# ScalarE copies the rough scores of both heads out of PSUM, where it copied head 1's: cross-attention and mixture of experts on one core

## The chip, the cores and the metric

The kernel runs on one core of one Trainium2 chip. The metric is the device time of one launch in microseconds (us), the median of several runs. The core has TensorE (PE; its weight loads are listed as PEld), VectorE (DVE), ScalarE (ACT), GpSimd (POOL) and SyncE (SP), which issues most DMAs.

## The reference

One transformer layer on x [1, 2048, 256] with a context [1, 1601, 192], 16 heads of 64, and 8 experts:

```python
q = (layernorm(x) @ Wq).reshape(B, Nq, 16, 64)
k = (context @ Wk).reshape(B, Nk, 16, 64)
v = (context @ Wv).reshape(B, Nk, 16, 64)
attn = softmax(einsum('bqhd,bkhd->bhqk', q, k) * 0.125)
x = x + einsum('bhqk,bkhd->bqhd', attn, v).reshape(B, Nq, 1024) @ Wo + bo
# then x = x + ffn(layernorm(x)): a router softmax, for each expert its 513 best
# tokens, gelu(tokens @ w1 + b1) @ w2 + b2, times the gate, added back at the tokens
```

## The kernel before

There are four phases: a prologue (transposes, weights split in high and low parts, values), the attention, its output projection, and the experts. The change lies in the attention.

**Pairs, units, slots.** The attention goes over 8 pairs of heads; head 0 of a pair lies in partitions 0 to 63, head 1 in 64 to 127. A pair has 4 units of 512 queries, a unit 13 slots, one for each tile of 128 keys. A slot is six score matmuls (three terms for each head), one exponential of 128x1024 on ScalarE (line 910), and the values matmuls (line 738), which run a group of slots behind. Slots are issued in groups, `GROUPS = ((0,), (1, 2), (3, 4), (5, 6), (7, 8), (9, 10), (11, 12))`: on TensorE a group is the rough job of its first slot, that slot's scores, then the second slot's scores with its rough job woven in (head 0, a score of head 1, a score of head 0, head 1), then the values of the group before, then small work. In the text "2.1" is unit 1 of pair 2.

**Rough jobs.** The softmax needs a bound on each query's scores before the exponentials, so each unit's scores are computed once roughly, one to two units ahead, in 13 jobs of both heads (`rough_job`: slot s does job (s + 4) % 13). Head 0's rough matmul writes one bank of `ps_m`, head 1's the other; VectorE takes the maxima (`rough_max`, line 94; job 12 has another shape, line 97). The matmul of the next job waits until its bank is free. For the kept jobs, `KEPT = (0, 2, 5, 7, 9, 11)`, which fall on the first slots of the groups (9, 11, 1, 3, 5, 7), ScalarE first copies head 1's bank to the SBUF tile `kept` (line 580), and VectorE reduces that; head 0 of the same job is reduced straight from PSUM.

**The order on each engine is written out by hand.**
- ScalarE, per group: the kept copy of the group's first slot, the group's exponentials, then what `copies` has for its last slot: `act_o` (line 759) at slot 0, `act_den` (764) at 4, `act_proj` (651, 653) at 2 and 8, `act_mrow` (608) at 10, and the steps of the key differences below.
- VectorE, per slot: the add of tiles 2 and 3 ahead of the rough job at slot 4, the rough job's two reductions, then an add of a tile (`DVE_TILES = (2, 3, 7, 11, 12)`, 128x1024, line 810, into `acc_d`), or `dve_proj` (661, 664, 668) at slots 3 and 9. The next unit's maximum is taken at slot 9.
- GpSimd: the other eight tiles' adds into `acc_p`, the join of both sums (746) once VectorE has added tile 12, the normalisation (789), and its share of the key differences.

**Key differences.** In units 1 and 2 (and the head of 3) the keys of the next pair are made in four blocks c. For each block GpSimd subtracts (`pool_diff`, line 679), ScalarE rounds the high half (`act_diff`, 685, placed by `DIFF_HI`), GpSimd makes the low half (`pool_diff_lo`, 691, placed by `DIFF_LO`; for block 1 at unit 1 after the add of tile 10 and the normalisation), and ScalarE keeps the block's tail (`act_keep`, 696, placed by `DIFF_KEEP`; for block 1 at unit 2, slot 0, behind `act_o`), which waits for `diff_lo_done`.

Of the kernel before, what the change touches and what calls it, by code (L numbers as in the profile page):

```python
# [6 lines left out]
ACT = mybir.ActivationFunctionType  # L7
# [64 lines left out]
MJOBS = 13  # L72
ROUGH_LEAD = 2
KEPT = (0, 2, 5, 7, 9, 11)


def rough_scores(S, G, pe, bank, b, hd, c, j):

    rows, q0 = rows_of(hd), c * S.QC
    if j < MJOBS - 1:  # L80
        t, k0 = q0 + (j // S.MF) * P, (j % S.MF) * S.MC
        last = pe.matmul(bank[:, 0:S.MC], G.q_hi[rows, t:t + P], G.k_hi[b][rows, k0:k0 + S.MC], start=True, stop=True)  # L82
    else:
        for i in range(S.QT):
            last = pe.matmul(bank[:, i * S.MT:(i + 1) * S.MT], G.q_hi[rows, q0 + i * P:q0 + (i + 1) * P],
                             G.k_hi[b][rows, S.NK - S.MT:S.NK], start=True, stop=True)
    last.then_inc(G.rough_ready[hd], 1)


def rough_max(S, G, dve, bank, hd, j, done=None):  # L90

    part = G.mx_part[:, hd * S.QT:(hd + 1) * S.QT, :]
    if j < MJOBS - 1:
        dve.tensor_reduce(part[:, j // S.MF, j % S.MF:j % S.MF + 1], bank[:, 0:S.MC], AX.X,  # L94
                          ALU.max).then_inc(done or G.rough_used[hd], 1)
    else:
        dve.tensor_reduce(part[:, :, S.MF], bank[:, 0:S.QT * S.MT].rearrange("p (t k) -> p t k", k=S.MT), AX.X,
                          ALU.max).then_inc(G.rough_used[hd], 1)
# [350 lines left out]
PROJ_PLACES = tuple((u, s) for u in range(UNITS) for s in (2, 8))  # L449
PROJ_BLOCKS = (("q", 3), ("k", 0), ("q", 0), ("k", 1), ("k", 2), ("k", 3), ("q", 1), ("q", 2))  # L450
DIFF_POOL = ((1, 0), (1, 5), (2, 0), (2, 5))
DIFF_HI = ((1, 4), (1, 10), (2, 4), (2, 12))
DIFF_LO = ((1, 2), (1, 6), (2, 2), (3, 0))
DIFF_KEEP = ((1, 8), (2, 0), (2, 8))
DEN_SLOT, MROW_SLOT = 4, 10
# [8 lines left out]
def wait_for(eng, s, count):  # L464

    if not (isinstance(count, int) and count <= 0):
        eng.wait_ge(s, count)
# [23 lines left out]
def phase_attention(nc, S, A, G, sem):  # L491
# [7 lines left out]
    with ExitStack() as ctx:  # L499
        def sb(name, shape, dt=F32):  # L500
            return ctx.enter_context(nc.sbuf_tensor(name, shape, dt))
# [17 lines left out]
        kept = sb("kept", [P, 2, S.MC])  # L519
# [4 lines left out]
        ps_m = ctx.enter_context(nc.psum_tensor("ps_m", [P, 2, QC], F32))  # L524
# [8 lines left out]
        rough_ready, rough_used = G.rough_ready, G.rough_used  # L533
# [4 lines left out]
        kept_made, kept_read = sem("kept_made"), sem("kept_read")  # L538
# [14 lines left out]
            pe.wait_ge(copied, count)  # L553


        def used_count(unit, j, hd):

            if hd == 0:
                return unit * MJOBS + j
            read = j - sum(k < j for k in KEPT)  # L560
            return MJOBS + (MJOBS - len(KEPT)) * (unit - 1) + read if not (isinstance(unit, int) and unit == 0) else j

        def pe_rough(pe, b, c, j, unit, heads=(0, 1)):
            for hd in heads:
                if hd and (j - 1) % MJOBS in KEPT:
                    pe.wait_ge(kept_made, kept_count((j - 1) % MJOBS, unit if j else unit - 1) + 1)
                else:
                    wait_for(pe, rough_used[hd], used_count(unit, j, hd))
                rough_scores(S, G, pe, ps_m[:, hd, :], b, hd, c, j)

        def kept_count(j, unit):

            return len(KEPT) * (unit - 1) + KEPT.index(j)

        def act_rough(act, j, unit, count):

            if j in KEPT:
                wait_for(act, kept_read, kept_count(j, unit) - 1)
                act.wait_ge(rough_ready[1], count + 1)
                act.activation(kept[:, KEPT.index(j) % 2, :], ps_m[:, 1, :], ACT.Copy).then_inc(kept_made, 1)  # L580

        def dve_rough(dve, j, unit, count):
            if j == 0:
                wait_for(dve, max_ready, unit)
            for hd in range(2):
                if hd and j in KEPT:
                    dve.wait_ge(kept_made, kept_count(j, unit) + 1)
                    rough_max(S, G, dve, kept[:, KEPT.index(j) % 2, :], hd, j, kept_read)
                else:
                    dve.wait_ge(rough_ready[hd], count + 1)  # L590
                    rough_max(S, G, dve, ps_m[:, hd, :], hd, j)

        def dve_max(dve, unit):

            for hd in range(2):
                dve.wait_ge(rough_used[hd], used_count(unit, MJOBS, hd))
            wait_for(dve, kept_read, len(KEPT) * unit)
            wait_for(dve, maxt_ready, unit)
            dve.tensor_reduce(mx[:], G.mx_part[:], AX.X, ALU.max).then_inc(max_ready, 1)

# [19 lines left out]
        def proj_count(p, n):  # L620

            return PROJ_JOBS * p + n - 1
# [23 lines left out]
        def act_proj(act, n, b, count):  # L646

            is_q, c = block_of(n)
            act.wait_ge(proj_ready, count + 1)
            if is_q:  # L650
                act.activation(q_hi[:, c * QC:(c + 1) * QC], ps_x[:], ACT.Copy).then_inc(stage_hi, 1)
            else:
                act.activation(k_hi[b][:, c * KC:(c + 1) * KC], ps_x[:, 0:KC], ACT.Copy).then_inc(stage_hi, 1)
# [27 lines left out]
        def act_diff(act, c, b, p):  # L681

            cols, to = diff_cols(c)
            act.wait_ge(diff_done, UNITS * p + c + 1)
            act.activation(d_hi[b][:, to], kw[:, cols], ACT.Copy).then_inc(diff_hi_done, 1)
# [127 lines left out]
        def pe_pair(pe, p, b, first=False, last=False):  # L813

            def rough(u, s, heads=(0, 1)):
                job = rough_job(u, s, last)
                if job:
                    j, ahead = job
                    other = u + ahead >= UNITS
                    c = (u + ahead) % UNITS  # L820
                    n = {("q", 0): PROJ_BLOCKS.index(("k", 2))}.get(("q", c), PROJ_BLOCKS.index(("q", c)))
                    made = p if other or n == 0 else p - 1
                    if j == 0 and not (first and not other):
                        pe.wait_ge(stage_lo, proj_count(made, n) + 1)
                    if j == S.MF - 1 and c == 0 and other:
                        pe.wait_ge(stage_lo, proj_count(made, PROJ_BLOCKS.index(("k", 3))) + 1)
                    pe_rough(pe, 1 - b if other else b, (u + ahead) % UNITS, j, p * UNITS + u + ahead, heads)
# [68 lines left out]
        def act_pair(act, p, b, first=False, last=False):  # L896
# [16 lines left out]
            def copies(u, s):  # L913
# [7 lines left out]
                if (u, s) in PROJ_PLACES and proj_here(PROJ_PLACES.index((u, s)), first, last):  # L921
                    n = PROJ_PLACES.index((u, s))
                    act_proj(act, n, 1 - b, proj_count(p, n))
                if (u, s) in DIFF_HI and not last:
                    act_diff(act, DIFF_HI.index((u, s)), 1 - b, p)
                if s == MROW_SLOT and not (last and u == UNITS - 1):
                    act_mrow(act, unit + 1)

            def rough(u, s):
                job = rough_job(u, s, last)  # L930
                if job:
                    j, ahead = job
                    act_rough(act, j, p * UNITS + u + ahead, (p * UNITS + u + ahead) * MJOBS + j)
# [126 lines left out]
        with nc.Block() as block:  # L1060
# [12 lines left out]
            @block.tensor  # L1073
            def _(pe):
                pe_maxt(pe, 0)
                for j in range(MAHEAD):
                    pe_rough(pe, 0, 1, j, 1)
                all_pairs(pe, pe_pair)
                for g in range(SLOTS - LAG, SLOTS):
                    pe_pv(pe, g, (NP - 1) * SLOTS + g, NP * UNITS - 1, NP - 1, 1)  # L1080

            @block.scalar
            def _(act):
                act_mrow(act, 0)
                for j in range(MAHEAD):
                    act_rough(act, j, 1, MJOBS + j)
                all_pairs(act, act_pair)
                act_o(act, NP * UNITS - 1)

            @block.vector  # L1090
            def _(dve):
                dve_max(dve, 0)
                for j in range(MAHEAD):
                    dve_rough(dve, j, 1, MJOBS + j)
                all_pairs(dve, dve_pair)
                add_tile(dve, ND - 1, UNITS - 1, NP * UNITS - 1, NP * SLOTS - KT, dve=True)
# [893 lines left out]
```

## Time and profile before

| what | value |
|---|---|
| median of 3 runs | 1433.66 us (1431.53 to 1433.77) |
| the profiled execution | 1441.22 us, its span 1439.4 us |
| busy share of the span, PE / DVE / ACT / POOL | 91% / 71% / 55% / 63% |
| between 300 and 600 us (attention), PE / DVE / ACT / POOL busy | 296.93 / 234.11 / 186.06 / 232.27 us |
| granted TensorE clock, whole span / 300 to 600 us | 0.958 / 1.00 |

The profile comes from one execution. Busy time is the union of an engine's instructions; the ends of matmuls are modelled, so that TensorE is often shown as busy right up to a start that in truth had to wait. Starts are the surer thing to compare. "L82" is line 82 of the kernel.

### The profile page before, as it was taken

The numbers are of one execution on the slowest core, as the hardware profiler recorded it, in microseconds if no ns is written. First come the engines' busy times: TensorE is split into PE (matmuls) and PEld (weight loads), VectorE is DVE, ScalarE is ACT, GpSimd is POOL, SyncE is SP. The second block draws the span as 40 slices with busy tenths as digits, with TensorE's granted clock in tenths as the row PEclk, the third lists the DMA queues.
The fourth block names the chain that finished last, engine by engine and source line by source line (L and its number), as shares of the span: only waits on it lengthen the run. The fifth ranks groups of instructions, "written<-read, shape, count | busy, mean of one in ns | idle before, by whom it ended". The sixth has DMA issues, their size and how long they took to land. (4 is left out here: it accounts for less than half of the span.)

```text
span 1439.4 us, 25028 instructions
## 1 busy us (share of the span) xinstructions
PE 1314.9 (91%) x8354; PEld 830.2 (58%) x8354; DVE 1028.2 (71%) x1677; ACT 792.8 (55%) x1073; POOL 901.0 (63%) x459
## 2 busy tenths in 40 slices
PE   4889999999999999999999999999989715999995
PEld 3645555455555555555555555555439715999995
DVE  6567777777777778777777877877796574665552
ACT  2326666566666566666566666666554113656652
POOL 3306887786788688778768877868783003345453
PEclk8889999999999999999999999999999856999998
DMA  8260001001000100100010010011306232444422
GB/s 250 109 202 1 16 23 54 24 16 54 17 23 18 62 16 16 54 24 16 25 54 16 16 62 16 23 45 67 114 30 220 62 117 92 119 127 106 97 39 24
DMA packets 75492, 88.81 MB, mean 62 GB/s; under 512 B 10443, under 2 KB 55532, under 8 KB 75372
## 3 DMA queue, kind: packets, MB, share of 16 engines
q1 hardware_dynamic: 68588, 78.32, 16.6%
q0 software_dynamic: 6784, 8.94, 3.8%
q8 instruction: 69, 1.13, 0.3%
q14 instruction: 51, 0.42, 0.1%
HBM read 58.98 MB, written 27.99 MB: 60 GB/s over the span
## 5 line engine op out<-in xcount | busy, mean ns | idle before, releaser
L810 POOL TENSOR_TENSOR acc_p<-acc_p,x_in 128x1024 f32<-128x1024 f32 x192 | 489.6, 2550 | 129.1 <-ACT x_in L910 123.0
L94 DVE TENSOR_REDUCE mx_part<-ps_m 128x1 f32<-128x512 f32 x558 | 366.9, 685 | 184.1 <-PE ps_m L82 182.3
L910 ACT ACTIVATE x_in<-ps_s 128x1024 f32<-128x1024 f32 x384 | 379.4, 1023 | 98.8 <-PE ps_s L726 74.0
L738 PE MATMUL ps_o<-x_in,v 128*64 128x512 f32 x1664 | 406.2, 606 | 0.0
L715 PE MATMUL ps_s<-q,k 64*128 64x512 f32 x2496 | 384.3, 395 | 0.9 <-ACT x_in L910 0.9
L715 PEld LDWEIGHTS ps_s<-q,k 64*128 64x128 f32 x2496 | 273.3, 185 | 43.4 <-ACT x_in L910 6.6
L82 PE MATMUL ps_m<-k,q 64*128 64x512 f32 x744 | 217.8, 457 | 14.8 <-ACT kept L580 6.1
L738 PEld LDWEIGHTS ps_o<-x_in,v 128*64 128x64 f32 x1664 | 99.5, 136 | 179.6 <-issue 142.2
L82 PEld LDWEIGHTS ps_m<-k,q 64*128 64x128 f32 x744 | 102.1, 185 | 153.8 <-issue 98.0
L810 DVE TENSOR_TENSOR acc_d<-acc_d,x_in 128x1024 f32<-128x1024 f32 x96 | 167.7, 1747 | 5.9 <-ACT x_in L910 5.5
L94 DVE TENSOR_REDUCE mx_part<-kept 128x1 f32<-128x512 f32 x186 | 127.6, 686 | 24.8 <-ACT kept L580 22.8
L580 ACT ACTIVATE kept<-ps_m 128x512 f32<-128x512 f32 x186 | 110.8, 596 | 52.6 <-PE ps_m L82 50.5
L1505 POOL DMA_INDIRECT xg<-table,idx_g x40 | 45.9, 1146 | 134.5 <-DVE idx_g L1495 124.8
L746 POOL TENSOR_TENSOR acc_p<-acc_p,acc_d 128x1024 f32<-128x1024 f32 x32 | 77.5, 2422 | 76.4 <-DVE acc_d L810 75.0
L810 POOL TENSOR_TENSOR acc_p<-x_in 128x1024 f32<-128x1024 f32 x32 | 77.5, 2421 | 50.3 <-ACT x_in L910 50.3
L1573 DVE TENSOR_TENSOR h_lo<-h_f,h_hi 128x516 fp32r<-128x516 f32 x64 | 44.6, 696 | 67.7 <-ACT h_hi L1566 64.2
L1644 POOL DMA_INDIRECT out<-y_sb,idx_s x40 | 66.1, 1652 | 30.7 <-DVE y_sb L1636 20.6
L1556 PE MATMUL ps_h<-xgt_hi,w_hi 128*128 128x258 f32 x256 | 76.8, 300 | 5.5 <-ACT h_f L1563 5.5
L1556 PE MATMUL ps_h<-xgt_lo,w_hi 128*128 128x258 f32 x256 | 73.2, 286 | 0.0
L1556 PE MATMUL ps_h<-xgt_hi,w_lo 128*128 128x258 f32 x256 | 73.0, 285 | 0.0
L1563 ACT ACTIVATE h_f<-ps_h,b_t 128x516 f32<-128x516 f32 x64 | 44.2, 690 | 36.4 <-PE ps_h L1556 30.6
L1556 PEld LDWEIGHTS ps_h<-xgt_hi,w_hi 128*128 128x128 f32 x256 | 49.1, 192 | 7.8 <-ACT h_f L1563 7.6
(246 smaller groups left out, 1963.6 us busy)
## 6 DMA issues: line engine op xcount, KB each, us to landing
w_in<-in_w SPq DMA_DIRECT2D x16, 1024.0 KB, 5.0
v_st<-rec_scr SPq DMA_DIRECT2D x64, 128.0 KB, 2.9
o_scr<-v_st SPq DMA_DIRECT2D x32, 256.0 KB, 2.1
v_scr<-c_in SPq DMA_DIRECT2D x13, 512.0 KB, 2.6
v<-v_scr SPq DMA_DIRECT2D x8, 832.0 KB, 5.3
c<-o_scr SPq DMA_DIRECT2D x2, 1792.0 KB, 9.0
x_in<-in_x SPq DMA_DIRECT2D x4, 512.0 KB, 8.8
k<-o_scr SPq DMA_DIRECT2D x1, 2048.0 KB, 9.1
```

What stands on the lines that cost most here:

```text
L82: last = pe.matmul(bank[:, 0:S.MC], G.q_hi[rows, t:t + P], G.k_hi[b][rows, k0:k0 + S.MC], start=True, stop=True)
L94: dve.tensor_reduce(part[:, j // S.MF, j % S.MF:j % S.MF + 1], bank[:, 0:S.MC], AX.X, ALU.max).then_inc(done or G.rough_used[hd], 1)
L580: act.activation(kept[:, KEPT.index(j) % 2, :], ps_m[:, 1, :], ACT.Copy).then_inc(kept_made, 1)
L715: done = pe.matmul(ps_s[:, g % 2, hd * QC:(hd + 1) * QC], k[r, :], q[r, u * QC:(u + 1) * QC], start=(s < 2 and n == 0), stop=(s >= 2 and n ...
L738: last = pe.matmul(ps_o[hd * HP:hd * HP + DH, :], v[b][:, s, hd * DH:(hd + 1) * DH], probs[:, g % RING, hd * QC:(hd + 1) * QC], start=(s = ...
L746: pool.tensor_tensor(acc_p[:, u % 2, :], acc_p[:, u % 2, :], acc_d[:], ALU.add).then_inc(joined, 1)
L810: eng.tensor_tensor(acc, other, probs[:, (u * KT + t) % RING, :], ALU.add).then_inc(done, 1)
L910: act.activation(probs[:, g % RING, :], ps_s[:, g % 2, :], ACT.Exp, bias=G.pad_bias[:, 0:1] if s == KT - 1 else 0.0, scale=SCALE).then_inc ...
L1505: pool.indirect_dma_start(xg[b][:, j, :], None, G.table, bass.IndirectOffsetOnAxis(ap=idx_g[b][:, j:j + 1], axis=0)).then_inc(gathered[b], 16)
L1556: last = pe.matmul(ps_h[:, (h + 1) % 2, c, 0:HS], w[:, k, cols], x[:, k, c * HS:(c + 1) * HS], start=(n == 0), stop=(n == len(terms) - 1))
L1573: dve.tensor_tensor(h_lo[:, h, :], h_f[:, h % 2, :], raw(h_hi[:, h, :]), ALU.subtract).then_inc(h_lo_done, 1)
L1644: pool.indirect_dma_start(out[0], bass.IndirectOffsetOnAxis(ap=idx_s[b][0:n, j:j + 1], axis=0), y_sb[b][0:n, j, :], None, compute_op=ALU.a ...
```

## The change

For the six kept jobs ScalarE now copies both heads' banks, head 0's and then head 1's, each to its own half of `kept` (before, the two halves were used in turn by head 1's copies), and VectorE reduces both from there. The waits follow: TensorE's next rough matmul of either head waits for the copy of its bank, and a copy waits until VectorE has read the previous contents of its half. Besides, the rounding of the high half of block 1 moves from behind slot 10 to behind slot 12 of unit 1.

```diff
-DIFF_HI = ((1, 4), (1, 10), (2, 4), (2, 12))
+DIFF_HI = ((1, 4), (1, 12), (2, 4), (2, 12))
...
         def pe_rough(pe, b, c, j, unit, heads=(0, 1)):
             for hd in heads:
-                if hd and (j - 1) % MJOBS in KEPT:
-                    pe.wait_ge(kept_made, kept_count((j - 1) % MJOBS, unit if j else unit - 1) + 1)
+                if (j - 1) % MJOBS in KEPT:
+                    pe.wait_ge(kept_made, kept_count((j - 1) % MJOBS, unit if j else unit - 1) + hd + 1)
                 else:
-                    wait_for(pe, rough_used[hd], used_count(unit, j, hd))
+                    wait_for(pe, rough_used[hd], used_count(unit, j))
                 rough_scores(S, G, pe, ps_m[:, hd, :], b, hd, c, j)
...
         def act_rough(act, j, unit, count):
 
             if j in KEPT:
-                wait_for(act, kept_read, kept_count(j, unit) - 1)
-                act.wait_ge(rough_ready[1], count + 1)
-                act.activation(kept[:, KEPT.index(j) % 2, :], ps_m[:, 1, :], ACT.Copy).then_inc(kept_made, 1)
+                for hd in range(2):
+                    wait_for(act, kept_read, kept_count(j, unit) + hd - 1)
+                    act.wait_ge(rough_ready[hd], count + 1)
+                    act.activation(kept[:, hd, :], ps_m[:, hd, :], ACT.Copy).then_inc(kept_made, 1)
...
             for hd in range(2):
-                if hd and j in KEPT:
-                    dve.wait_ge(kept_made, kept_count(j, unit) + 1)
-                    rough_max(S, G, dve, kept[:, KEPT.index(j) % 2, :], hd, j, kept_read)
+                if j in KEPT:
+                    dve.wait_ge(kept_made, kept_count(j, unit) + hd + 1)
+                    rough_max(S, G, dve, kept[:, hd, :], hd, j, kept_read)
                 else:
                     dve.wait_ge(rough_ready[hd], count + 1)
                     rough_max(S, G, dve, ps_m[:, hd, :], hd, j)
```

`kept_count` counts two copies for each kept job, and `used_count` leaves the kept jobs out for both heads.

## Rows read from the trace of the kernel before

**Rows 1.** The page's costliest groups: count, busy us, mean ns, idle before and its releaser.

```profile
L94 DVE TENSOR_REDUCE mx_part<-ps_m 128x1 f32<-128x512 f32 x558 | 366.9, 685 | 184.1 <-PE ps_m L82 182.3
...
L82 PE MATMUL ps_m<-k,q 64*128 64x512 f32 x744 | 217.8, 457 | 14.8 <-ACT kept L580 6.1
...
L94 DVE TENSOR_REDUCE mx_part<-kept 128x1 f32<-128x512 f32 x186 | 127.6, 686 | 24.8 <-ACT kept L580 22.8
L580 ACT ACTIVATE kept<-ps_m 128x512 f32<-128x512 f32 x186 | 110.8, 596 | 52.6 <-PE ps_m L82 50.5
```

**Rows 2.** Timeline, unit 2.0, slots 3 to 5: start us, length us, engine, instructions, idle before.

```profile
353.24 0.60 ACT L651 ACTIVATE q<-ps_x 128x512 fp32r<-128x512 f32 x1 [1.55 <-PE ps_x L643]
...
353.68 0.69 DVE L94 TENSOR_REDUCE mx_part<-ps_m 128x1 f32<-128x512 f32 x1 [1.98 <-PE ps_m L82]
353.74 0.59 ACT L580 ACTIVATE kept<-ps_m 128x512 f32<-128x512 f32 x1
...
354.36 0.69 DVE L94 TENSOR_REDUCE mx_part<-kept 128x1 f32<-128x512 f32 x1
354.40 1.94 ACT L910 ACTIVATE x_in<-ps_s 128x1024 f32<-128x1024 f32 x2
...
354.88 0.39 PE L82 MATMUL ps_m<-k,q 64*128 64x512 f32 x1
354.97 0.68 DVE L661 TENSOR_TENSOR q<-ps_x,q 128x512 fp32r<-128x512 f32 x1
...
355.56 1.21 DVE L810 TENSOR_TENSOR acc_d<-x_in 128x1024 f32<-128x1024 f32 x1
...
356.70 1.28 DVE L94 TENSOR_REDUCE mx_part<-ps_m 128x1 f32<-128x512 f32 x2
...
357.93 0.59 PE L82 MATMUL ps_m<-k,q 64*128 64x512 f32 x2
```

**Rows 3.** Timeline, unit 2.0 slot 10 to unit 2.1 slot 0, VectorE and TensorE.

```profile
370.00 1.28 DVE L94 TENSOR_REDUCE mx_part<-ps_m 128x1 f32<-128x512 f32 x2
...
371.36 0.50 PE L82 MATMUL ps_m<-k,q 64*128 64x512 f32 x2
...
375.27 0.50 PE L82 MATMUL ps_m<-k,q 64*128 64x512 f32 x2
```

**Rows 4.** Timeline, unit 2.3, slots 10 and 11.

```profile
461.69 1.28 DVE L94 TENSOR_REDUCE mx_part<-ps_m 128x1 f32<-128x512 f32 x2
...
463.38 0.50 PE L82 MATMUL ps_m<-k,q 64*128 64x512 f32 x2
```

**Rows 5.** Timeline, unit 2.1 slot 11 to unit 2.2 slot 0, TensorE and ScalarE.

```profile
401.63 0.50 PE L82 MATMUL ps_m<-k,q 64*128 64x512 f32 x2
...
403.41 0.55 ACT L685 ACTIVATE k<-kw 128x416 fp32r<-128x416 f32 x1 [2.69 <-POOL kw L679]
...
404.64 0.49 PE L82 MATMUL ps_m<-k,q 64*128 64x512 f32 x1 [0.88 <-ACT kept L580]
...
406.93 0.50 PE L82 MATMUL ps_m<-k,q 64*128 64x512 f32 x2
```

**Rows 6.** The same stretch, GpSimd and VectorE.

```profile
399.95 2.37 POOL L810 TENSOR_TENSOR acc_p<-acc_p,x_in 128x1024 f32<-128x1024 f32 x1 [0.66 <-ACT x_in L910]
...
402.27 1.10 POOL L679 TENSOR_TENSOR kw<-kw 128x416 f32<-128x416 f32 x1
...
406.42 1.57 DVE L810 TENSOR_TENSOR acc_d<-acc_d,x_in 128x1024 f32<-128x1024 f32 x1
406.86 2.06 POOL L691 TENSOR_TENSOR k<-kw,k 128x416 fp32r<-128x416 f32 x1
...
409.11 1.21 DVE L810 TENSOR_TENSOR acc_d<-acc_d,x_in 128x1024 f32<-128x1024 f32 x1
```

**Rows 7.** Timeline, unit 2.2, slots 1 and 2: ScalarE's keep, TensorE's job 6.

```profile
410.77 0.41 ACT L696 ACTIVATE kw<-kw 128x256 f32<-128x256 f32 x1
...
411.89 0.59 PE L82 MATMUL ps_m<-k,q 64*128 64x512 f32 x2
```

More of the change, by code:

```diff
@@ L553, in x_wait, with used_count @@
             pe.wait_ge(copied, count)
-        def used_count(unit, j, hd):
-            if hd == 0:
-                return unit * MJOBS + j
+        def used_count(unit, j):
             read = j - sum(k < j for k in KEPT)
@@ L564, in pe_rough @@
             for hd in heads:
-                if hd and (j - 1) % MJOBS in KEPT:
-                    pe.wait_ge(kept_made, kept_count((j - 1) % MJOBS, unit if j else unit - 1) + 1)
+                if (j - 1) % MJOBS in KEPT:
+                    pe.wait_ge(kept_made, kept_count((j - 1) % MJOBS, unit if j else unit - 1) + hd + 1)
                 else:
-                    wait_for(pe, rough_used[hd], used_count(unit, j, hd))
+                    wait_for(pe, rough_used[hd], used_count(unit, j))
                 rough_scores(S, G, pe, ps_m[:, hd, :], b, hd, c, j)
         def kept_count(j, unit):
-            return len(KEPT) * (unit - 1) + KEPT.index(j)
+            return 2 * (len(KEPT) * (unit - 1) + KEPT.index(j))
         def act_rough(act, j, unit, count):
             if j in KEPT:
-                wait_for(act, kept_read, kept_count(j, unit) - 1)
-                act.wait_ge(rough_ready[1], count + 1)
-                act.activation(kept[:, KEPT.index(j) % 2, :], ps_m[:, 1, :], ACT.Copy).then_inc(kept_made, 1)
+                for hd in range(2):
+                    wait_for(act, kept_read, kept_count(j, unit) + hd - 1)
+                    act.wait_ge(rough_ready[hd], count + 1)
+                    act.activation(kept[:, hd, :], ps_m[:, hd, :], ACT.Copy).then_inc(kept_made, 1)
         def dve_rough(dve, j, unit, count):
@@ L595, in dve_max @@
             for hd in range(2):
-                dve.wait_ge(rough_used[hd], used_count(unit, MJOBS, hd))
-            wait_for(dve, kept_read, len(KEPT) * unit)
+                dve.wait_ge(rough_used[hd], used_count(unit, MJOBS))
+            wait_for(dve, kept_read, 2 * len(KEPT) * unit)
             wait_for(dve, maxt_ready, unit)
```

## The prediction

> **What bounds the kernel now.** I read the stages first: from about 100 to 1075 us runs the attention, and there TensorE has nearly no idle time, while ScalarE, VectorE and GpSimd all have some. So the attention is paced by TensorE's own stream plus whatever makes it wait, and the change touches nothing else. Next the costliest groups [rows 1]: TensorE's rough matmuls (line 82) have 14.8 us of idle in front of them, 6.1 of it ended by ScalarE's kept copy. That looks like all there is to win, but a wait is shown as idle only when the modelled end of the matmul before it lies earlier, so I went to the order of time, where starts can be compared, and wrote down for each rough matmul how long ago its bank had come free. Two places stand out.
>
> At slot 5 head 1's rough matmul always starts right behind VectorE's reduction of job 8. In [rows 2] the pair at 357.93 lasts 0.59 where one that starts together lasts 0.50 (371.36 in [rows 3]), so its second half starts at about 358.03; VectorE's two reductions end at 356.70 + 1.28 = 357.98. The 0.05 between them is the wake-up. There is no slack here, in any unit whose slot 5 I compared.
>
> At slot 11 of unit 0 it is nearly so: reductions of job 1 end at 370.00 + 1.28 = 371.28, the next rough pair starts at 371.36 [rows 3]. In unit 3 they end at 461.69 + 1.28 = 462.97, against 463.38 [rows 4].
>
> **What the change does, part by part.**
>
> *Copies.* ScalarE gets 186 more copies (6 kept jobs in each of 31 units) of 596 ns [rows 1], 111 us of work. It starts one 0.50 us after the one before (353.24 to 353.74 in [rows 2]); bounds for two kept copies in a row are this 0.50 and the full 0.60, and I take 0.50, since that row is the same engine, shape and source. Head 0's copy can go where head 1's went (both heads' matmuls end together), head 1's 0.50 later. The exponential behind it starts 0.07 after the copy's end (354.33, 354.40) and could overlap it by 0.1, so it is 0.3 late. TensorE needs that exponential two slots on, more than 2 us later: hidden. If ScalarE had no such gap it would cost 0.3 a group.
>
> *TensorE's wait for the copies.* Head 1's copy now ends at 354.33 + 0.50 = 354.83, and the matmul that wants the bank starts at 354.88 [rows 2]. It just fits: 0. With copies 0.60 apart it would cost 0.1 at each of slots 4, 6, 10 and 12.
>
> *VectorE's reductions.* Their number and length stay: from `kept` 686 ns, from PSUM 685 [rows 1]. The Trainium skill, page "VectorE: DVE Perf Modes", section "The TRN2 errata", gives an instruction on a PSUM source 62 cycles more fixed cost than one on SBUF, an estimate of 0.065 us less for each moved read. By that the sum below would be some 2 us smaller, as one moved read lies in each of its 35 chains; the rows say 0, and the sum goes by them.
>
> What changes is when they start. Before, head 0 was reduced from PSUM while ScalarE copied head 1: 353.68, then 354.36, right at the copy's end (354.33) [rows 2]. After, the read of head 0 must wait for that same instant, and head 1's follows one start-to-start later, 354.97 - 354.36 = 0.61. So VectorE leaves every kept job 0.60 late (0.60 to 0.69, if two reads from `kept` didn't overlap; I take 0.60). Behind it in the slot 3 chain stand, without a gap, the projection remainder (354.97), the add of tiles 2 and 3 (355.56) and job 8's reductions (356.70), and TensorE waits for the last of these. The exponential of slot 3, which the add needs too, is no bar (354.40 + 1.03 + 0.33 = 355.76; the add now starts at 356.16). So slot 5 costs 0.60 in each unit that has this chain: 3 in the first pair, 4 in each of six, 1 in the last: 28 x 0.60 = **16.8 us**. Three units have rough work but no projection at slot 3; there only the late exponential counts, between 0 and 0.33 each: **0.4** in all. After this stall head 0's bank is filled early and its copy done early, so the lateness is not carried on.
>
> Slot 11 by the same arithmetic: unit 0, job 1's reductions end 0.60 later, at 371.88, and the matmul goes from 371.36 to 371.93: 0.57. Unit 3: 463.57 + 0.05 - 463.38 = 0.24. Units 1 and 2 lie between 0 and unit 3's 0.24; I take 0.1 for one and count the other with the move. 0.91 x 7 pairs = **6.4 us**. In the other groups VectorE is idle before the next kept job (1.98 before 353.68 in [rows 2]), which soaks the 0.60 up; were that cover gone, each would cost up to 0.60.
>
> *The moved high half.* In unit 1 before the change ScalarE sits idle for 2.69 us in `act_diff`, waiting for GpSimd, so job 2's copy is late and TensorE stands still for 0.88 [rows 5]. From slot 11 to slot 0 it takes 406.93 - 401.63 = 5.30 against 375.27 - 371.36 = 3.91 in unit 0 [rows 3]: true loss 1.39, once in each of the 7 pairs that prepare a next one, 9.7 us (their idle is the 6.1 of [rows 1]). Moved behind slot 12 the conversion finds its input ready, and its 0.55 lies in ScalarE's idle time before the next unit's first exponential, so this comes back. But GpSimd doesn't get faster. From 399.95 to 406.86 + 2.06 = 408.92 it is busy without a gap [rows 6], and `act_keep` of unit 2 slot 0 waits for the end of that stretch, the low half `pool_diff_lo`. GpSimd's and VectorE's additions from SBUF exclude each other: VectorE's takes 1.57 at 406.42 where 1.21 is its clean length (409.11), and GpSimd's 2.06 at 406.86 where one of that size takes 1.10 (402.27). After the change this stretch starts 0.3 later (exponential 9), and VectorE's add of tile 12, which fell behind it at 409.11, comes before its end, because TensorE is 1.3 earlier: 399.95 + 0.3 + 8.97 + 1.2 = 410.4. `act_keep` then runs 410.5 to 410.9, and the two copies of job 5, each overlapping the instruction before it by 0.1, end at about 411.4 and 411.9. Head 1's matmul of job 6 goes at 411.95, where it went at about 412.1 before (the pair at 411.89 lasts 0.59, so its second half starts later) [rows 7]. So the stall moves two groups on and the move gains **0** to within 0.2; the other bound is 9.7 less an estimated 1.1, since behind `act_o` and an `act_keep` that waits for nothing head 1's copy would still be some 0.15 late (410.77 + 0.31 + 0.50 + 0.60 + 0.05 = 412.23 against 412.1) in each of 7 pairs: 8.6.
>
> **Sum.** 16.8 + 0.4 + 6.4 + 0 = 23.6 us. The profiled execution took 1441.2 us (span 1439.4 and 1.8 around it) and would take 1464.8; it is 7.6 us over the median of the runs, a difference that I leave as it is: 1433.7 + 23.6 = **1457.3 us**.
>
> **Rivals.**
> - *The move pays in full* (22%): `pool_diff_lo` is done before `act_o` ends, say because GpSimd gets its turn ahead of VectorE's add. For it: before, `act_keep` waited for nothing (410.77, back to back with `act_o`). Against: the sum over GpSimd above. 1457.3 - 8.6 = 1448.7.
> - *Faster* (8%): the copies free both banks by ScalarE alone, so a late VectorE no longer holds TensorE back behind kept jobs, and VectorE catches up before slot 5. For it: VectorE has idle time in every unit. It decides if the slot 3 chain has 0.6 us of slack; then what is left is the 9.7 of the move: 1424. Against: all that chain's rows touch.
> - *The second copy itself stops TensorE* (10%): copies 0.60 apart; 0.1 x 4 slots x 31 units = 12.4 more: 1469.7. The Trainium skill, "TensorEngine Tiling (Array Packing)", section "PSUM Bottleneck", advises to empty PSUM by ScalarE and VectorE together; this change puts one in series behind the other. By that rule alone each of the 186 kept jobs would lose its second copy's 0.50, an estimate of 93 us; the rows show most of it covered.
> - *VectorE soaks the delay up* (5%): no change within 0.2%, 1434.
> - The forecast: 50%; its own range 1452 to 1461. The remaining 5% are mixtures.
>
> The range from 1445 to 1464 holds the forecast and the first rival. Less than 0.2% (2.9 us) can't be told from no change by such a measurement; faster 0.08, same 0.05, slower 0.87.
>
> **What would show it.** At slot 5 the two halves of the rough pair 0.6 apart, the second right behind VectorE's reduction, in some 28 units; in unit 0 the same at slot 11. ScalarE copies in pairs 0.50 apart, 372 of them, and VectorE's first read of a kept job 1.2 us after its matmul, no longer 0.54. No stall at slot 12 of unit 1, but one at slot 2 of unit 2, ended by `kept`, behind an `act_keep` that waits for GpSimd. I would be wrong if the add at slot 4 didn't slide with the reads, or if that last stall is missing.

## The result, and the profile after

| what | before | after |
|---|---|---|
| median (4 runs each) | 1433.56 us (1431.53 to 1433.77) | 1449.87 us (1448.51 to 1452.32) |
| ratio of after to before, 95% interval | | 1.0119 (1.0101 to 1.0136) |
| the profiled execution, its span | 1441.22, 1439.4 us | 1449.97, 1448.2 us |
| busy share of the span, PE / DVE / ACT / POOL | 91 / 71 / 55 / 63% | 92 / 69 / 60 / 62% |
| busy from 300 to 600 us, the same four | 296.93 / 234.11 / 186.06 / 232.27 us | 297.61 / 219.68 / 206.36 / 232.40 us |

The change costs 16.3 us. That is inside the forecast's wide range, 7.4 us below the predicted 1457.3, and 1.2 us from the first rival's 1448.7.

Lines of the kernel after 579 or so carry a number that is one smaller than before (line 579 for 580, 690 for 691, 809 for 810). The page's costliest groups after the change, which answer to [rows 1]:

```profile
L94 DVE TENSOR_REDUCE mx_part<-kept 128x1 f32<-128x512 f32 x372 | 238.0, 681 | 255.9 <-ACT kept L579 255.7
...
L82 PE MATMUL ps_m<-k,q 64*128 64x512 f32 x744 | 245.7, 466 | 10.2 <-issue 3.5
L94 DVE TENSOR_REDUCE mx_part<-ps_m 128x1 f32<-128x512 f32 x372 | 237.9, 681 | 2.2 <-PE ps_m L82 2.1
L579 ACT ACTIVATE kept<-ps_m 128x512 f32<-128x512 f32 x372 | 203.4, 597 | 50.1 <-PE ps_m L82 48.5
```

There are 372 copies of 597 ns, as foreseen. They are busy for 203.4 us and not for 372 x 0.597 = 222, because two in a row overlap by 0.1. TensorE's idle in front of its rough matmuls fell from 14.8 to 10.2 us, while the kernel became 16.3 us slower: the 6.1 us ended by the kept copy are gone, and the new stalls lie behind modelled matmul ends, where the group doesn't show them. TensorE's busy time even rises. Whoever reads only that column gets the sign wrong.

What does show them is the start of head 1's rough matmul in every slot. I took the interval from each slot to the next in both traces and the difference of the two, for every pair, unit and slot. The attention stretches by 18.6 us in this pair of executions:

| where | sum over the pairs | each |
|---|---|---|
| slot 4 to 5, 28 units, and 0.30 in unit 0.0 | +16.3 us | 0.50 to 0.60 |
| slot 10 to 11, unit 0 / 1 / 2 / 3 (unit 1 without the last pair) | +3.9 / 0.5 / 0.6 / 1.6 = +6.6 | 0.5 to 0.6 / 0.08 / 0.09 / 0.23 |
| unit 1, slots 11 to 13 (the move) | -9.1 | -1.3 |
| unit 2, slots 1 to 3, pairs 0 to 6 | +1.4 | 0.1 at each of two slots |
| the rest: the first slots, loop turns, the last pair, and 1.49 at the start of unit 5.0 (see the clock, last section) | +3.4 | |

Against it the stretch after the last exponential took 365.7 us in the profiled execution of before and 357.1 in that of after. That is why the spans differ by only 8.8. The change touches nothing there, so I put these 8.6 us down to the two executions; the medians of the runs are the measure.

**Slot 5.** The timeline of the kernel after, unit 2.0, slots 3 to 5, answers to [rows 2]:

```profile
357.22 1.08 ACT L579 ACTIVATE kept<-ps_m 128x512 f32<-128x512 f32 x2
...
357.84 1.28 DVE L94 TENSOR_REDUCE mx_part<-kept 128x1 f32<-128x512 f32 x2 [2.42 <-ACT kept L579]
...
358.35 0.50 PE L82 MATMUL ps_m<-k,q 64*128 64x512 f32 x1
...
359.04 0.68 DVE L660 TENSOR_TENSOR q<-ps_x,q 128x512 fp32r<-128x512 f32 x1
359.64 1.22 DVE L809 TENSOR_TENSOR acc_d<-x_in 128x1024 f32<-128x1024 f32 x1
...
360.77 1.28 DVE L94 TENSOR_REDUCE mx_part<-ps_m 128x1 f32<-128x512 f32 x2
361.51 0.18 PEld L82 LDWEIGHTS ps_m<-k,q 64*128 64x128 f32 x1 [0.81 <-DVE mx_part L94]
361.51 1.09 PE L82 MATMUL ps_m<-k,q 64*128 64x512 f32 x2
...
362.10 0.18 PEld L82 LDWEIGHTS ps_m<-k,q 64*128 64x128 f32 x1 [0.41 <-DVE mx_part L94]
```

The pair of copies starts at 357.22 and lasts 1.08, so the second goes 0.48 to 0.50 after the first, and head 1's matmul at 358.35 just fits. VectorE has no read of head 0 from PSUM beside the first copy any more: its first read of the kept job is at 357.84, 1.22 after the matmul of that job (356.62), and then come, without a gap, the second, the projection, the add and the two reductions of job 8. These end at 362.05, and head 1's weights load at 362.10: the two halves of the rough pair start 0.59 apart, the second behind VectorE, as foreseen. From head 1's matmul of slot 4 to that of slot 5 it is 362.10 - 358.35 = 3.75 us, against 358.03 - 354.88 = 3.15 in [rows 2]. The 51 us of idle that the trace puts in front of this line's weight loads (mostly of 0.81 and 0.41, "DVE mx_part L94") are where the view shows the wait; most of it is ordinary spacing between weight loads, so only the starts price it.

**Slot 11 of unit 0**, the timeline that answers to [rows 3]:

```profile
374.65 1.28 DVE L94 TENSOR_REDUCE mx_part<-ps_m 128x1 f32<-128x512 f32 x2
...
375.98 0.18 PEld L82 LDWEIGHTS ps_m<-k,q 64*128 64x128 f32 x1 [0.30 <-DVE mx_part L94]
```

The reductions end at 375.93, and head 1 goes 0.05 later: the same chain, the same release.

**The moved high half.** The timeline of the kernel after from slot 11 of unit 2.1 to slot 2 of unit 2.2 answers to [rows 5 to 7]:

```profile
406.84 0.52 PE L82 MATMUL ps_m<-k,q 64*128 64x512 f32 x2
...
410.24 0.57 ACT L684 ACTIVATE k<-kw 128x416 fp32r<-128x416 f32 x1
410.39 1.79 DVE L809 TENSOR_TENSOR acc_d<-acc_d,x_in 128x1024 f32<-128x1024 f32 x1
410.80 0.50 PE L82 MATMUL ps_m<-k,q 64*128 64x512 f32 x2
...
411.06 2.26 POOL L788 TENSOR_TENSOR v_st<-v_st 128x512 f32<-128x512 f32 x1
...
413.28 1.06 POOL L690 TENSOR_TENSOR k<-kw,k 128x416 fp32r<-128x416 f32 x1
413.30 2.12 DVE L809 TENSOR_TENSOR acc_d<-acc_d,x_in 128x1024 f32<-128x1024 f32 x1
...
414.63 0.41 ACT L695 ACTIVATE kw<-kw 128x256 f32<-128x256 f32 x1
...
414.93 1.08 ACT L579 ACTIVATE kept<-ps_m 128x512 f32<-128x512 f32 x2
...
415.73 0.39 PE L82 MATMUL ps_m<-k,q 64*128 64x512 f32 x1
...
416.06 0.50 PE L82 MATMUL ps_m<-k,q 64*128 64x512 f32 x1
```

From slot 11 to the next unit it is 410.80 - 406.84 = 3.96 us, where it was 5.30 [rows 5] and 3.91 in an undisturbed unit [rows 3]: the stall is gone. And it didn't come back at slot 2. GpSimd's low half starts at 413.28 in its clean length of 1.06, VectorE's add of tile 12 is issued at 413.30 and takes 2.12, so here the add waited for GpSimd and not the other way round. In all seven pairs GpSimd is ahead by 0.02 to 0.03 us. The low half is done at 414.34, before `act_keep` is due at 414.63; `act_keep` runs back to back with `act_o`, as before.

### The profile page after: what moved, and what is told of

Read it like the earlier page. It is cut to its first block and busy times, and to the rows that moved or that the text cites. A ratio compares the mean times of both kernels' runs of the same rounds, so it can differ in the third digit from the quotient of the medians.

```text
span 1448.2 us, 25277 instructions
## 1 busy us (share of the span) xinstructions
PE 1334.8 (92%) x8354; PEld 852.0 (59%) x8354; DVE 1000.7 (69%) x1677; ACT 867.5 (60%) x1259; POOL 903.2 (62%) x459
## 3 DMA queue, kind: packets, MB, share of 16 engines
q1 hardware_dynamic: 68588, 78.32, 16.6%
## 5 line engine op out<-in xcount | busy, mean ns | idle before, releaser
L809 POOL TENSOR_TENSOR acc_p<-acc_p,x_in 128x1024 f32<-128x1024 f32 x192 | 497.9, 2593 | 141.2 <-ACT x_in L909 135.5
L94 DVE TENSOR_REDUCE mx_part<-kept 128x1 f32<-128x512 f32 x372 | 238.0, 681 | 255.9 <-ACT kept L579 255.7
L82 PE MATMUL ps_m<-k,q 64*128 64x512 f32 x744 | 245.7, 466 | 10.2 <-issue 3.5
L94 DVE TENSOR_REDUCE mx_part<-ps_m 128x1 f32<-128x512 f32 x372 | 237.9, 681 | 2.2 <-PE ps_m L82 2.1
L579 ACT ACTIVATE kept<-ps_m 128x512 f32<-128x512 f32 x372 | 203.4, 597 | 50.1 <-PE ps_m L82 48.5
L82 PEld LDWEIGHTS ps_m<-k,q 64*128 64x128 f32 x744 | 108.1, 186 | 160.3 <-issue 98.8
L809 DVE TENSOR_TENSOR acc_d<-acc_d,x_in 128x1024 f32<-128x1024 f32 x96 | 160.0, 1667 | 5.6 <-ACT x_in L909 5.3
L1643 POOL DMA_INDIRECT out<-y_sb,idx_s x40 | 62.9, 1571 | 32.9 <-DVE y_sb L1635 22.2
L788 POOL TENSOR_TENSOR v_st<-v_st 128x512 f32<-128x512 f32 x30 | 53.0, 1767 | 0.0
```

The lines of the kernel that those rows point to most:

```text
L579: act.activation(kept[:, hd, :], ps_m[:, hd, :], ACT.Copy).then_inc(kept_made, 1)
L788: eng.tensor_tensor(o_n[:, u % 2, :], o_sb, rec, ALU.mult).then_inc(o_ready, 1)
L809: eng.tensor_tensor(acc, other, probs[:, (u * KT + t) % RING, :], ALU.add).then_inc(done, 1)
L1643: pool.indirect_dma_start(out[0], bass.IndirectOffsetOnAxis(ap=idx_s[b][0:n, j:j + 1], axis=0), y_sb[b][0:n, j, :], None, compute_op=ALU.a ...
```

## Experiments

Two theories stood against each other. The first: the loss is one chain on VectorE in slot 3 to 5 (0.6 in each of 28 units) and a smaller one at slot 11, and the move gives its 1.3 a pair back only because GpSimd wins the port by 0.02 us. The rival: the second copy itself, on ScalarE or at TensorE's wait for it, makes the loss, and the gain of the move doesn't hang on the port. The move alone, the copies alone, the kernel without job 7's head 0 copy and the nudge were measured beside ten runs of before (median 1433.49 us), the other four beside eleven (1434.44); where runs of the two groups are compared, their ratios are the better measure.

### The move alone

```diff
# the kernel before
-DIFF_HI = ((1, 4), (1, 10), (2, 4), (2, 12))
+DIFF_HI = ((1, 4), (1, 12), (2, 4), (2, 12))
```

> The kernel before with the high half of block 1 moved behind slot 12 and nothing else. Theory A (the move pays): the wait of slot 12 in unit 1 goes, 1.3 us in each of 7 pairs, and nothing comes back at slot 2 of unit 2: 9 us less than before, about 1424.5. Theory B (as the prediction's sum had it, the stall moves two groups on): act_keep waits for GpSimd, and the time stays within 3 us of before, 1431 to 1434.

Measured: 1426.65 us (1424.49 to 1427.31), ratio 0.9947 (0.9932 to 0.9961): theory A, 2.2 us short of its 1424.5, since something does come back. By the intervals unit 1 gains 8.8 + 0.7 = 9.5 us at slots 11 to 13, and 1.9 are given back in unit 2 at slot 1 to 2, 0.25 to 0.31 in each pair. The timeline of this kernel at that place, unit 2.2:

```profile
404.66 1.07 POOL L691 TENSOR_TENSOR k<-kw,k 128x416 fp32r<-128x416 f32 x1
404.69 2.12 DVE L810 TENSOR_TENSOR acc_d<-acc_d,x_in 128x1024 f32<-128x1024 f32 x1
...
406.73 0.68 DVE L94 TENSOR_REDUCE mx_part<-ps_m 128x1 f32<-128x512 f32 x1
...
407.46 0.18 PEld L82 LDWEIGHTS ps_m<-k,q 64*128 64x128 f32 x1 [0.42 <-DVE mx_part L94]
```

The port goes the same way as in the kernel after, by 0.03 us. Here head 0 of job 5 is still reduced from PSUM, and that read stands behind the slow add: it ends at 407.41 and TensorE's matmul of job 6 goes 0.05 later. So the move alone is a gain, 6.8 us, and what eats into it in these seven pairs is VectorE's add, waiting where GpSimd used to wait.

In the profiled execution 1.8 us more go in the last pair, at slot 10 to 11 of unit 7.1. The stretches there show why. Columns: stretch, its length, busy PE, PEld, DVE, ACT, POOL with counts, granted clock, share and GB/s of the DMAs:

```profile
1000.00:1005.00 5.00, 2.49 (x14) 1.37 (x12) 4.97 (x6) 1.62 (x2) 4.00 (x2) 0.82 0.16 54
1005.00:1010.00 5.00, 4.38 (x12) 1.27 (x12) 2.45 (x4) 1.02 (x1) 3.95 (x2) 0.50 0.00 0
```

and the rows of TensorE in them:

```profile
1001.92 0.75 PE L82 MATMUL ps_m<-k,q 64*128 64x512 f32 x2 [1.80 <-DVE mx_part L97]
...
1005.62 0.79 PE L82 MATMUL ps_m<-k,q 64*128 64x512 f32 x1 [1.33 <-DVE mx_part L94]
```

After a stall of 1.80 us, in a stretch in which TensorE worked half of the time, its granted clock falls to 0.50, the lower of its two levels (1.2 GHz), and stays there over the second stall of 1.33; the one rough matmul takes 0.79. From 1010 us on it is 1.00 again. The kernel before has the same first stall and a longer second one, 1.81 and 1.78 us, and its clock stayed at 1.00 over them (1005 to 1020 us). So the stalls may invite the dip but don't settle it.

### The copies alone

```diff
# the kernel after
-DIFF_HI = ((1, 4), (1, 12), (2, 4), (2, 12))
+DIFF_HI = ((1, 4), (1, 10), (2, 4), (2, 12))
```

> The changed kernel with the high half of block 1 back behind slot 10 of unit 1. Theory A (two separate effects, copies cost, the move pays): the wait at slot 12 of unit 1 stays and grows by the second copy's 0.5 us in 7 pairs: before + 16.3 (slot 5) + 6.6 (slot 11) + 3.5, about 1459 to 1461, 9 to 12 above the changed kernel. Theory B (the move is worth nothing): the same time as the changed kernel, 1450.

Measured: 1466.65 us (1465.0 to 1467.91), ratio 1.0229 (1.0214 to 1.0243), 16.8 us slower than after. Theory B is out, and theory A had put it too low: it gave 9 to 12 us. The timeline at slot 11 of unit 2.1, where the high half is back:

```profile
414.13 0.55 ACT L684 ACTIVATE k<-kw 128x416 fp32r<-128x416 f32 x1 [2.68 <-POOL kw L678]
...
414.74 1.05 ACT L579 ACTIVATE kept<-ps_m 128x512 f32<-128x512 f32 x2
...
415.36 0.50 PE L82 MATMUL ps_m<-k,q 64*128 64x512 f32 x1 [1.52 <-ACT kept L579]
...
415.84 0.50 PE L82 MATMUL ps_m<-k,q 64*128 64x512 f32 x1
```

ScalarE waits 2.68 us for GpSimd, as in [rows 5], but now both heads' banks hang on it: head 0 stands 1.52 us (before, 0.88 in front of head 1), and head 1 another 0.48 behind the second copy. The intervals say 1.9 us a pair more than after here, 13.2 over seven pairs, and 13.5 over the whole attention; the other 3.3 of the medians' 16.8 are not found in the two traces. So the move is worth 6.8 us in the kernel before and 16.8 in the one with the copies. The two parts don't add: 33.2 for the copies alone less 6.8 would be 26.4, and both together cost 16.3. Put the other way round, the copies cost 23.2 us in the kernel that has the move (1449.87 - 1426.65).

### Head 0 of job 7 straight from PSUM again

Each head gets its own list of kept jobs and its own semaphores; head 0's leaves out job 7, the one whose lateness slides to slot 5.

```diff
# the kernel after
-KEPT = (0, 2, 5, 7, 9, 11)
+KEPT = ((0, 2, 5, 9, 11), (0, 2, 5, 7, 9, 11))
...
-            if j in KEPT:
-                for hd in range(2):
-                    wait_for(act, kept_read, kept_count(j, unit) + hd - 1)
+            for hd in range(2):
+                if j in KEPT[hd]:
+                    wait_for(act, kept_read[hd], kept_count(j, unit, hd))
```

> The changed kernel, but head 0 of job 7 (slot 3) is reduced straight from PSUM again; each head has its own pair of semaphores for it. Theory A (VectorE's chain behind slot 3 sets slot 5): the 0.6 us split of the rough pair at slot 5 goes in 28 units, 16 to 17 us less than the changed kernel, about 1433.5. Theory B (the second copy on ScalarE or the later exponential costs it): no more than a sixth of the loss goes, about 1447.

Measured: 1438.98 us (1437.85 to 1440.03), ratio 1.0035 (1.0023 to 1.0047), 10.9 us faster than after, where theory A gave 16 to 17. By the intervals slot 4 to 5 loses all of its stall, 16.2 us. But 5.9 come back behind it: slot 5 to 6 +1.4 in unit 1 and +2.9 in unit 2, slot 6 to 7 +0.6, 0.7 and 0.3 in units 0 to 2. The timeline of unit 2.2, slots 5 and 6:

```profile
421.78 0.60 ACT L764 ACTIVATE den_sb<-ps_x 128x512 f32<-128x512 f32 x1 [1.69 <-PE ps_x L752]
422.28 0.54 ACT L685 ACTIVATE k<-kw 128x416 fp32r<-128x416 f32 x1
422.72 1.07 ACT L579 ACTIVATE kept<-ps_m 128x512 f32<-128x512 f32 x2
...
423.36 0.50 PE L82 MATMUL ps_m<-k,q 64*128 64x512 f32 x1
...
423.85 0.49 PE L82 MATMUL ps_m<-k,q 64*128 64x512 f32 x1
```

Job 9's copies stand behind `act_den` and `act_diff`: its matmuls start at 421.67, the first copy only at 422.72, and TensorE's next ones go right behind the two copies. In the kernel after, with the stall at slot 5 in place, these intervals didn't grow (slot 5 to 6 by 0.0 in sum). So I read it that a part of the added copies' price had been hidden in another part's stall.

### Head 0 of job 7 alone

The kernel of the move alone, with head 0's list `(7,)`: of the six added copies of a unit only this one, by the same edit as above.

```diff
# the kernel after
-KEPT = (0, 2, 5, 7, 9, 11)
+KEPT = ((7,), (0, 2, 5, 7, 9, 11))
```

> The moved high half, and of the six kept jobs only job 7 (slot 3) has head 0 copied by ScalarE; the other five reduce head 0 from PSUM. Theory A (that chain alone makes most of the loss): the rough pair of slot 5 is split by 0.6 us in 28 units, 16 to 17 us more than the run with the move alone (1426.6), about 1443. Theory B (the loss comes from ScalarE's total load, 111 us more work over all kept jobs): a sixth of it, 1430.

Measured: 1443.22 us (1441.66 to 1447.35), ratio 1.0066 (1.0053 to 1.008), against 0.9947 for the move alone: 16.6 us in the medians, 17.1 by the ratios, 15.9 by the intervals at slot 4 to 5 (4.1, 4.1, 3.7 and 4.0 in units 0 to 3). The timeline of unit 2.0, slot 5:

```profile
358.59 1.96 DVE L94 TENSOR_REDUCE mx_part<-ps_m 128x1 f32<-128x512 f32 x3
...
359.33 0.18 PEld L82 LDWEIGHTS ps_m<-k,q 64*128 64x128 f32 x1 [0.81 <-DVE mx_part L94]
359.93 0.18 PEld L82 LDWEIGHTS ps_m<-k,q 64*128 64x128 f32 x1 [0.42 <-DVE mx_part L94]
```

31 of the 186 added copies, one in each unit, make 16.6 of the 23.2 us that all of them cost beside the move; slot 11 has 6.6 by the intervals. The two weight loads stand 0.60 apart, each released by a reduction. The rival would have spread the cost over the six jobs; this settles slot 5.

### A nudge at the port

A memset of 128x16 on GpSimd, in front of the low half of block 1, once in each of the seven pairs that prepare a next one. The outputs stay what they are; GpSimd is 0.1 us later there.

```diff
# the kernel after
+        nudge = sb("nudge", [P, 16])
...
                     if (u, k) in DIFF_POOL and not last:
                         pool_diff(pool, DIFF_POOL.index((u, k)), p)
+                    if (u, k) == DIFF_LO[1] and not last:
+                        pool.memset(nudge[:], 0.0)
```

> The changed kernel with one tiny GpSimd instruction (a memset of 128x16, under 0.2 us) between the normalisation and the low half of block 1, in 7 pairs. Theory A (the order of two instructions 0.02 us apart decides: in the changed kernel GpSimd's low half goes ahead of VectorE's add of tile 12): the add now goes first, the low half ends 1.1 us later, act_keep waits, head 1 of job 6 is 0.7 to 1.1 late in unit 2 of 7 pairs, 5 to 8 us more than the changed kernel, 1455 to 1458. Theory B (the low half is never the last thing that act_keep waits for): the time of the changed kernel to 1 us, 1450.

Measured: 1455.05 us (1454.34 to 1456.93), ratio 1.0146 (1.013 to 1.0161), 5.2 us slower than after for 7 x 0.10 us of work on an engine that is not the bottleneck. The timeline at the start of unit 2.2:

```profile
415.64 0.10 POOL L991 MEMSET nudge<- 128x16 f32 x1
415.69 1.21 DVE L810 TENSOR_TENSOR acc_d<-acc_d,x_in 128x1024 f32<-128x1024 f32 x1
415.71 2.13 POOL L691 TENSOR_TENSOR k<-kw,k 128x416 fp32r<-128x416 f32 x1
...
417.88 0.42 ACT L696 ACTIVATE kw<-kw 128x256 f32<-128x256 f32 x1 [0.78 <-POOL k L691]
418.20 1.07 ACT L580 ACTIVATE kept<-ps_m 128x512 f32<-128x512 f32 x2
418.83 0.50 PE L82 MATMUL ps_m<-k,q 64*128 64x512 f32 x1 [0.57 <-ACT kept L580]
```

Now the add goes first, in its clean 1.21, and the low half takes 2.13. `act_keep` waits 0.78 for it, the copies stand behind `act_keep`, and TensorE waits for the copies. That is, row for row, the chain for which the prediction gave the whole gain of the move away. By the intervals it costs 0.74 to 0.89 in each of seven pairs, 5.7 us at slot 1 to 2 of unit 2. The chain is real; the kernel after escapes it by the 0.02 us between 413.28 and 413.30. (Both profiled executions also have one dip of TensorE's clock, 1.5 to 1.6 us, each in another unit; in the difference they cancel.)

### The add behind the reductions

If job 8's reductions are what TensorE waits for, the add of tiles 2 and 3 could stand behind them. The edit swaps the two on VectorE at slot 4; one kernel has it on top of after, one on top of the move alone.

```diff
-                if s == DVE_TILES[1] + 1:
-                    add_tile(dve, 0, u, unit, slot - s, dve=True)
                 if job:
                     j, ahead = job
                     dve_rough(dve, j, unit + ahead, (unit + ahead) * MJOBS + j)
+                if s == DVE_TILES[1] + 1:
+                    add_tile(dve, 0, u, unit, slot - s, dve=True)
```

> The changed kernel with VectorE's add of tiles 2 and 3 behind job 8's reductions instead of ahead of them. Theory A (the split at slot 5 is the place in the queue of what stands ahead of job 8, 1.2 us of add): the slot 5 loss goes, up to 16 us less than the changed kernel, 1434 to 1436, less what the add then costs job 9. Theory B (GpSimd's add of tile 4, 2.4 us, has the port by then and the late add waits for it): jobs 9 and 10 are reduced late instead, slot 7 stalls 0.5 to 1 us a unit, 1450 to 1465.

> The same swap of add and reductions in the kernel with the move alone (head 1 copied only). Theory A: the 0.1 us by which slot 5 was late goes, 2 to 3 us less than 1426.6. Theory B (port): the add waits for GpSimd, 5 to 20 us more.

Measured: on after 1451.84 us (1447.64 to 1452.94), ratio 1.0112 (1.0096 to 1.0128), no better than after's 1.0119; on the move alone 1449.9 us (1449.46 to 1451.37), ratio 1.0107 (1.0092 to 1.0122), where that kernel has 0.9947: 23 us lost, a little more than the 5 to 20 of its theory B. On after, slot 4 to 5 gives its stall back (-17.4 us), and slots 5 to 8 take 6.0 + 13.5 - 2.3 = 17.2. The timeline of the first, unit 2.0, slots 4 to 7:

```profile
361.54 2.38 POOL L809 TENSOR_TENSOR acc_p<-acc_p,x_in 128x1024 f32<-128x1024 f32 x1 [2.90 <-ACT x_in L909]
362.08 2.92 DVE L809 TENSOR_TENSOR acc_d<-x_in 128x1024 f32<-128x1024 f32 x1
...
366.88 0.18 PEld L82 LDWEIGHTS ps_m<-k,q 64*128 64x128 f32 x1 [0.81 <-DVE mx_part L94]
```

The add, 1.22 us long ahead of the reductions, takes 2.92 behind them: GpSimd's own add is already under way (361.54 + 2.38 = 363.92), and VectorE's ends 1.08 behind that, at 365.00. All that follows on VectorE slides by it. On the move alone slot 5 to 6 grows by 27.1 us (1.3 in each of the units 0, 1 and 3, nothing in unit 2), and slot 4 to 5 gives 3.6 back. So the add's place ahead of the reductions is worth 23 us in that kernel, and the obvious repair of the change costs what it saves.

### The last pair's late reductions

In the last pair VectorE makes the low part of the output weights (line 977, 2.84 us) in unit 1 behind slot 7, in front of job 12's reductions; the two stalls above lie behind it. The edit moves it to slot 9 of unit 2, where this pair has no rough work, and the loads of x and the bias behind it, from unit 2 to unit 3.

```diff
# the kernel with the move alone
-                if last and u == 1 and s == 7:
+                if last and u == 2 and s == 9:
                     dve.wait_ge(wo_hi_done, 1)
                     dve.tensor_tensor(G.wo_lo[:], wo_in, raw(G.wo_hi[:]), ALU.subtract).then_inc(wo_split, 1)
...
             if u == 2:
                 sp.wait_ge(o_stored[0], 32 * (NP - 1) + 16)
                 sp_ot(sp, 0, slice(NP - 1, NP))
                 sp.wait_ge(proj_ready, PROJ_JOBS * (NP - 1))
                 sp_ot(sp, 1, slice(0, NP - 1))
+            if u == 3:
                 sp.wait_ge(wo_split, 1)
...
-            if u == 3:
                 sp.wait_ge(o_stored[1], 32 * (NP - 1) + 16)
```

> The kernel with the move alone, and in the last pair the low half of the output weights (2.8 us on VectorE) two thirds of a unit later, at unit 2 slot 9, where no rough jobs follow; the load into the tile that it frees goes behind it. Theory A (in the last pair TensorE waits for job 12's and job 0's reductions because of it, 1.8 and 1.3 us, and loses some 2 us more to its lower clock afterwards): 4 to 6 us less, about 1421.5. Theory B (the later load of x holds up the last unit's bias or the output phase): no gain, 1426 or more.

Measured: 1424.5 us (1421.95 to 1424.83), ratio 0.9924 (0.9911 to 0.9936): 2.2 us less than the move alone in the medians, 3.3 by the ratios, and neither the 4 to 6 of theory A nor its B. By the intervals against the move alone, slots 8 to 11 of unit 7.1 gain 2.1 + 2.3 + 1.8 = 6.3 us, and 1.7 go again in the last unit. The same stretch of this kernel:

```profile
1005.00:1010.00 5.00, 5.00 (x33) 2.04 (x29) 3.52 (x6) 3.08 (x5) 4.86 (x3) 1.00 0.00 1
```

TensorE works through and its clock stays whole. 2.1 of the 6.3 (1.8 and 0.28, what the move alone had lost against before in these slots) I put down to the dip; without it 6.3 - 2.1 - 1.7 = 2.5 are left. The 1.7 are the price of the new place: VectorE's instruction, 2.84 us long before, takes 4.38 there beside GpSimd's adds (1029.95), GpSimd's end late in turn, and at 1042.19 ScalarE's `act_o` has waited 3.03 us for GpSimd's normalisation, with the next exponentials behind it. The intervals of the two ratios touch, so the order of these two kernels is likely and not certain. It is the fastest kernel of the study, 0.8% under before.

## Why the prediction was wrong about the move and right about the chain

- **Copies: right.** 372 of 597 ns, the second 0.5 after the first, and TensorE's matmul behind the second one fits, in slots 4, 6, 10 and 12 alike (none of the intervals into them grew by over 0.06). The rival in which the second copy itself stops TensorE falls, except where something on ScalarE ahead of it is late.
- **VectorE's reads: right in what moves and in its size.** The two reads of a kept job take 1.28 together, and VectorE comes out of it 0.60 later. The Trainium skill's 62 cycles more for a PSUM source ("VectorE: DVE Perf Modes", "The TRN2 errata") would by estimate have made the reads from `kept` 0.065 us shorter; after the change both kinds have a mean of 681 ns, so this trace doesn't show it, and the sum that went by the rows stands.
- **Slot 5: right.** 16.8 foreseen; the traces give 16.0 in the 28 units (0.57 each), and the one copy that makes it, run alone, 16.6 in the medians.
- **Three units without projection: too much.** 0.4 foreseen; unit 0.0 has 0.30, the two of the last pair 0.
- **Slot 11: right in sum,** 6.4 against 6.6. Unit 0 was 0.54 a pair for 0.57, unit 3 0.23 for 0.24; units 1 and 2 have 0.08 and 0.09 each where I had given 0.1 to one.
- **The move: wrong.** "The move gains 0" is the step that failed, and its size is -7.7 us: 9.1 gained where 9.7 was foreseen, and 1.4 given back where the step gave back all. By the prediction's own sign ("or if that last stall is missing") it was wrong here. What it said of GpSimd was right: it is busy without a gap from 405.37 to 414.34, 8.97 us, the very length taken from [rows 6]. The failed term is the 1.2 us added to that for VectorE's add of tile 12. It was added because the add would come "before its end", but an add that comes while the low half is under way waits itself; it lengthens GpSimd's stretch only if it starts first. In the trace GpSimd starts 0.02 us ahead. The nudged kernel shows the foreseen chain in full once the order is the other, and even then it costs 5.7: by the traces the move would stand at -9.1 + 1.4 + 5.7 = -2.0 there, not at 0. So the step was wrong in the order and, by 2 us, in the price.
- **Why the two are so close.** Before, the add of tile 11 held up the low half (406.42, and 2.06 at 406.86 in [rows 6]), and the normalisation ahead of it ran clean:

```profile
405.63 1.28 POOL L789 TENSOR_TENSOR v_st<-v_st 128x512 f32<-128x512 f32 x1
```

  After, that add comes earlier and holds up the normalisation, 2.26 us at 411.06, and the low half is clean. The add ends at 410.39 + 1.79 = 412.18. From there GpSimd has the rest of the normalisation to do and starts the low half 1.10 us later (413.28), while VectorE has two reductions and starts the next add 1.12 later (413.30). Both restart from one instant, which is why the 0.02 us come again in every pair.
- **The sum.** With -7.7 in place of 0 the sum is 1433.7 + 16.8 + 0.4 + 6.4 - 7.7 = 1449.6, against 1449.9 measured. It fits better than it may claim to: in the profiled pair 3.4 us lie in places that the prediction doesn't speak of (1.5 of them one dip of the clock), and the medians differ by 16.3 us, 2.3 less than that pair's attention.
- **The first rival came in.** It said that GpSimd gets its turn ahead of the add. Of its detail, head 1's copy some 0.15 late, the trace has 0.1 at each of two slots. 22% was too little for it. Summed as the prediction summed them, the rows of before even spoke for it: the low half would start at 399.95 + 0.3 + 6.91 = 407.2 and the add at 409.11 - 1.3 = 407.8. But both starts move when the add of tile 11 moves, which that sum leaves out. A sum good to some tenths can't say which is first, and an even chance for the two orders would have been the honest reading.

Open: what decides whether the clock dips (last section), and the 8.6 us by which the two profiled executions differ behind the attention.

## What to carry to other kernels

An added copy costs little by its own length, and much where its reader stands at the head of a queue that has no gap up to the next release: look for the chains, of the six, in which the 0.6 us arrives (slot 5, and slot 11 in part), and price those times their count. Stalls cover one another: a stall removed uncovers the lateness behind it (5.9 of 16.2 us here), and two edits that touch the same wait don't add (6.8 or 16.8 for the same move). Where two engines that exclude each other are issued within the error of your sum, give both orders a chance, and try a nudge of a tenth of a microsecond: it tells at the price of one run how much hangs on the order.

## What the runs showed of the hardware

VectorE's addition of two SBUF tiles and GpSimd's exclude each other: 2.12 for 1.21 (413.30 in after), 2.13 for 1.06 (415.71 in the nudged kernel), 2.92 for 1.22 (362.08). The one that starts first keeps its clean length, even if it is 0.02 us ahead; the other, if it is VectorE's, ends 1.08 us after the first one's end. The Trainium skill says the same ("SBUF — State Buffer", "SBUF: two separate sides": an exclusive lock, held for the whole instruction by whichever starts first), and all three pairs of rows agree. What I had not expected is how much a tie is worth: 0.10 us of memset on GpSimd in seven places moved the kernel by 5.2 us.

The granted clock fell to 0.50 from 1003.2 to 1010.0 us in the last pair of the move alone, after a stall of 1.80 us. In the profiled execution of before, with the same stall and a longer second one, and in that of the kernel with the stalls taken away, it stayed at 1.00 there. Shorter dips lie in the middle of the attention. In the kernel after one follows the turn of the loop into pair 5, where TensorE has waited 1.88 us in front of its first rough job (725.61), and it is the 1.49 us of the table. Eight values matmuls take 3.42 us in it and 1.94 ahead of it:

```profile
721.79 1.94 PE L737 MATMUL ps_o<-x_in,v 128*64 128x512 f32 x8
...
726.98 3.42 PE L737 MATMUL ps_o<-x_in,v 128*64 128x512 f32 x8
```

and the stretch (columns as above) has the clock:

```profile
727.30:730.70 3.40, 3.40 (x10) 0.86 (x8) 1.26 (x2) 1.09 (x2) 1.98 (x1) 0.50 0.00 0
```

Such a dip of 3.4 us costs 1.5 to 1.7. The copies alone (544.5), job 7 alone (473.2), the nudged kernel (478.9) and the add behind the reductions on after (727.8) have one too, each after a wait of 1.5 to 2.0 us. The same kernels have such waits without a dip (1.67 at 474.59 in after), so the wait alone doesn't decide it. Two traces compared by their intervals have to be looked at for it first.
